# Attention and output projection in one block, with the projection's first halves formed in the attention's last steps

## What was changed

The projection is no longer a block of its own: its instructions follow the attention's on each engine, with semaphores in place of the meeting of all engines. Its buffers and the second feed-forward part's inputs are given places under buffers of the attention (`Late`). The first group's weight halves and the first chunk's multiplication and halves move into the attention's last steps (`j` from `PER + 1` to `PER + 6`, last turn only; the pipeline's last step of TensorE is `PER + 8`). The first loads are issued in another order. In each turn the projection issues all matmuls with the results' upper half before those with the lower half, and waits for the lower half after the first of them.

```diff
+class Late:
+    def __init__(self, nc, sems, at, keys):
+        ...
+        w, o = REP * L * 4, 512 // S * P * 4
+        small = at + 2 * KC * HK * D * 4
+        sums = small + (LATE_SMALL + 31) // 32 * 32
+        split = sums + KB * T * 4
+        self.w_hi, self.w_lo = ([place(f"op_w{h}{q}", [P, REP, L], at + (2 * q + i) * w, F32R) for q in range(2)]
+                                for i, h in enumerate(("hi", "lo")))
+        self.o_hi, self.o_lo = ([place(f"op_o{h}{q}", [P, 512 // S, P], (keys + i * o, split + i * 2 * 2 * NKEY * 4)[q], F32R)
+                                 for q in range(2)] for i, h in enumerate(("hi", "lo")))
+        self.att = place("att", [P, KB, T], sums)
+        self.x_hi = place("f1_x_hi", [P, KB, T], at, F32R)
+        self.inputs = Inputs(nc, None, sems, "1", small)
+        ...

 def attention(...), sync:
-            e.dma_start(w_raw[:, :, :], dram["wo"][0:REP, :, :].rearrange("h d o -> d h o")).then_inc(s_w, 16)
             part = o_raw.shape[2]
+            e.wait_ge(s_lo, (B - 1) * (UB // 2))
             for c in range(2):
                 for q in range(2):
                     e.wait_ge(s_ot[q], 32 * (c + 1) * part // 2 + 32)
+                e.dma_start(ri_b[:, c, :], ri_rows(ri_d, 0, c)).then_inc(s_or[c], 16)
                 e.dma_start(o_raw[:, c, :, :], o_t[c * part:(c + 1) * part, :, 0:P].rearrange("b d x -> d b x")).then_inc(s_or[c], 16)
-            e.wait_ge(s_lo, (B - 1) * (UB // 2))
-            for c in range(2):
-                e.dma_start(ri_b[:, c, :], ri_rows(ri_d, 0, c)).then_inc(s_or[c], 16)
+                if c == 0:
+                    e.dma_start(w_raw[:, :, :], dram["wo"][0:REP, :, :].rearrange("h d o -> d h o")).then_inc(s_w, 16)

 attention, vector:
+                if isinstance(u, int) and PER + 1 <= j < PER + 5:
+                    if j == PER + 1:
+                        e.wait_ge(s_or[0], 32)
+                    n = 512 // S // 4
+                    part = slice((j - PER - 1) * n, (j - PER) * n)
+                    o = o_raw[:, 0, part, :].rearrange("p b x -> p (b x)")
+                    ins = e.tensor_tensor(o, o, ri_b[:, 0, part.start * P:part.stop * P], ALU.mult)
+                    if j == PER + 4:
+                        ins.then_inc(s_on, 1)
+                if isinstance(u, int) and PER + 3 <= j < PER + 3 + REP:
+                    r = j - PER - 3
+                    e.wait_ge(late.s_whi, r + 1)
+                    e.tensor_tensor(late.w_lo[0][:, r, :], w_raw[:, r, :], late.w_hi[0][:, r, :].bitcast(F32),
+                                    ALU.subtract).then_inc(late.s_wlo, 1)
+                if isinstance(u, int) and j == PER + 6:
+                    e.wait_ge(late.s_ohi, 1)
+                    e.tensor_tensor(late.o_lo[0][:, :, :], o_raw[:, 0, :, :], late.o_hi[0][:, :, :].bitcast(F32),
+                                    ALU.subtract).then_inc(late.s_olo, 1)
             ...
             steps(e, step)
-            for c in range(2):
-                e.wait_ge(s_or[c], 32)
-                o = o_raw[:, c, :, :].rearrange("p b x -> p (b x)")
-                e.tensor_tensor(o, o, ri_b[:, c, :], ALU.mult).then_inc(s_on, 1)
+            e.wait_ge(s_or[1], 32)
+            o = o_raw[:, 1, :, :].rearrange("p b x -> p (b x)")
+            e.tensor_tensor(o, o, ri_b[:, 1, :], ALU.mult).then_inc(s_on, 1)

 attention, scalar:
+                if isinstance(u, int) and PER + 2 <= j < PER + 2 + REP:
+                    if j == PER + 2:
+                        e.wait_ge(s_w, 16)
+                        e.wait_ge(s_nw, (B - 1) * 2)
+                    r = j - PER - 2
+                    e.activation(late.w_hi[0][:, r, :], w_raw[:, r, :], ACT.Copy).then_inc(late.s_whi, 1)
+                if isinstance(u, int) and j == PER + 5:
+                    e.wait_ge(s_on, 1)
+                    e.wait_ge(s_lo, B * UB // 2)
+                    e.activation(late.o_hi[0][:, :, :], o_raw[:, 0, :, :], ACT.Copy).then_inc(late.s_ohi, 1)

 output_projection, gpsimd (the first group's share falls away):
+        e.wait_ge(s_nw, 2 * B)
+        e.wait_ge(s_copied, 2 * B + 1)
         inputs.clear(e)
-                halve(0, 0)
         halve(1, 1)

 output_projection, tensor:
+            if isinstance(u, int) and u == 0:
+                e.wait_ge(s_max, B * HK)
+            if isinstance(u, int) and u == 1:
+                e.wait_ge(s_copied, 2 * B + 1)
+            e.wait_ge(s_ohi, u + 1)
+            wait(e, s_acc, (u - 1) * KB)
+            for ob in range(KB):
+                cols, out = slice(ob * P, (ob + 1) * P), ps[:, bank + ob, :]
                 for r in range(REP):
-                    e.wait_ge(s_olo, u + 1)
-                    wait(e, s_acc, (u - 1) * KB)
-                    for ob in range(KB):
-                        for r in range(REP):
-                            cols, x = slice(ob * P, (ob + 1) * P), slice(r * S, (r + 1) * S)
-                            out = ps[:, bank + ob, :]
-                            e.matmul(out, w_hi[:, par, r, cols], o_hi[:, q, :, x], start=(r == 0), stop=False)
-                            e.matmul(out, w_hi[:, par, r, cols], o_lo[:, q, :, x], start=False, stop=False)
-                            last = e.matmul(out, w_lo[:, par, r, cols], o_hi[:, q, :, x], start=False, stop=(r == REP - 1))
-                    last.then_inc(s_mm, 1)
+                    x = slice(r * S, (r + 1) * S)
+                    e.matmul(out, w_hi[par][:, r, cols], o_hi[q][:, :, x], start=(r == 0), stop=False)
+                    e.matmul(out, w_lo[par][:, r, cols], o_hi[q][:, :, x], start=False, stop=False)
+                if ob == 0:
+                    e.wait_ge(s_olo, u + 1)
+                for r in range(REP):
+                    x = slice(r * S, (r + 1) * S)
+                    last = e.matmul(out, w_hi[par][:, r, cols], o_lo[q][:, :, x], start=False, stop=(r == REP - 1))
+            last.then_inc(s_mm, 1)

 build:
+                late = Late(nc, sems, place, place - 4 * (KT_SIZE + QK_SIZE) + 2 * KT_SIZE)
                 ...
-        with last:
-            second_in = Inputs(nc, last, last, "1")
-            att = last.enter_context(nc.sbuf_tensor("att", [P, KB, T], F32))
-            output_projection(nc, ps, dram, o_t, ri_d, att, results, second_in)
-            raw.close()
+                output_projection(nc, block, sems, ps, dram, o_t, ri_d, results, late, attended)
+            last.close()
```

More of the change, by code:

```diff
@@ L407, with __init__, sb @@
 class Inputs:
-    def __init__(self, nc, ctx, sems, tag, side=None):
-        sb = lambda n, s: ctx.enter_context(nc.sbuf_tensor(f"f{tag}_{n}", s, F32, side=side))
+    def __init__(self, nc, ctx, sems, tag, at=None):
+        def sb(n, shape):
+            if at is None:
+                return ctx.enter_context(nc.sbuf_tensor(f"f{tag}_{n}", shape, F32))
+            x = nc.alloc_sbuf_tensor_at(f"f{tag}_{n}", shape, F32, offset=self.end)
+            self.end += (math.prod(shape[1:]) * 4 + 31) // 32 * 32
+            return x
+        self.end = at
         self.w = sb("w", [P, KB, L])
@@ L432, in load, with ffn @@
         e.dma_start(self.lb[:, :], dram[lb_n]).then_inc(self.s_b, 16)
-def ffn(nc, block, sems, ps, dram, inputs, tag, act, src, out, scaling, cst, resid, route, hw, halves=None, weights=None):
+def ffn(nc, block, sems, ps, dram, inputs, tag, act, src, out, scaling, cst, resid, route, hw, halves=None, weights=None, upper=None):
     NB = T // 512
@@ L448, in ffn @@
         a_hi, a_lo = (sb(n, [P, KB, E * R], F32R) for n in ("a_hi", "a_lo"))
-        x_hi, x_lo = halves if halves else (sb(n, [P, KB, T], F32R) for n in ("x_hi", "x_lo"))
+        x_hi, x_lo = halves if halves else (upper, sb("x_lo", [P, KB, T], F32R))
         lgt, wexp = (sb(n, [P, 512]) for n in ("lgt", "wexp"))
@@ L980, in project @@
         return s_proj, s_stage, s_t, s_qr, stores
+LATE_SMALL = 4 * (KB * (L + E * R + S) + L + KB)
 class Early:
@@ L1023, in load, with place, attention @@
         e.dma_start(self.page[:, :], src).then_inc(self.s_in, 16)
-def attention(nc, block, sems, ps, dram, cst, k_t, qk_t, v_own, o_t, ri_d, keys, results, early, projected):
+class Late:
+    def __init__(self, nc, sems, at, keys):
+        def place(n, shape, offset, d=F32):
+            return nc.alloc_sbuf_tensor_at(n, shape, d, offset=offset)
+        w, o = REP * L * 4, 512 // S * P * 4
[9 more added lines that the diff above has]
+        self.inputs = Inputs(nc, None, sems, "1", small)
+        self.end = split
+        self.s_whi, self.s_wlo, self.s_ohi, self.s_olo = (sems.enter_context(nc.semaphore("op_" + n)) for n in ("whi", "wlo", "ohi", "olo"))
+def attention(nc, block, sems, ps, dram, cst, k_t, qk_t, v_own, o_t, ri_d, keys, results, early, projected, late):
     UB = HK
@@ L1328, in _ @@
             steps(e, step)
+        return s_max, s_nw, s_o
 def ri_rows(ri_d, g, c):
@@ L1335, in ri_rows, with output_projection @@
     return row.rearrange("o b x -> o (b x)").broadcast_to([P, n * P])
```

(161 more changed lines are left out.)

## The program it belongs to

```python
# x: 64 sequences of 32 tokens, 512 wide; 32 query heads, 8 key heads, D = 128
q = _rope(_rmsnorm(x @ Wq.T)); k = _rope(_rmsnorm(x @ Wk.T)); v = x @ Wv.T
k_all = concatenate([k_cache[block_table], k])      # 512 cached keys and 32 own
v_all = concatenate([v_cache[block_table], v])
scores = einsum('bqhd,bkhd->bhqk', q, k_all) / sqrt(D)     # masked beyond the cached length
o = einsum('bhqk,bkhd->bqhd', softmax(scores), v_all).reshape(bsz, seqlen, HQ * D)
att = einsum('bse,de->bsd', o, Wo)
x = x + ffn(att, ...)     # base product, top-2 of 8 low-rank experts
```

## Baseline

| what | value |
|---|---|
| time, median of 3 | 2462.75 us (2462.73 to 2462.99) |
| profiled execution | 2461.88 us, span 2460.1 us |
| PE busy | 2399.5 us, 98% of the span |
| DVE busy | 1886.4 us, 77% |
| ACT busy | 1321.3 us, 54% |
| POOL busy | 721.8 us, 29% |
| mean granted TensorE clock | 0.993 |

### Profiler output for the unedited kernel

How to read it: one execution, slowest core, us unless ns; L and a number is a source line. 1 busy time by engine, 2 the same in 40 slices (tenths; PEclk the granted TensorE clock), 3 DMA queues, 4 the chain that set the end, 5 groups by cost and what they waited for, 6 DMA issues and landing times. The chain is left out here.

```text
span 2460.1 us, 54004 instructions
## 1 busy us (share of the span) xinstructions
PE 2399.5 (98%) x16104; PEld 2165.2 (88%) x16104; DVE 1886.4 (77%) x3312; ACT 1321.3 (54%) x3758; POOL 721.8 (29%) x714
## 2 busy tenths in 40 slices
PE   4999999999999999999999999999999989999999
PEld 4888777787777999999999999999999987777777
DVE  7559999999951788888888888888888866665653
ACT  2335555555543677777777777777777751111120
POOL 1106666666641122222222222222223221231100
PEclk8999999999999999999999999999999999999999
DMA  8732333333347688888888888888888886656522
GB/s 311 257 120 86 94 98 94 99 110 98 94 135 247 216 287 284 305 300 280 298 302 290 282 301 298 286 290 300 299 279 297 301 272 212 228 189 213 195 69 103
DMA packets 434117, 542.36 MB, mean 220 GB/s; under 512 B 36980, under 2 KB 350100, under 8 KB 429460
## 3 DMA queue, kind: packets, MB, share of 16 engines
q1 hardware_dynamic: 390724, 394.24, 48.5%
q0 software_dynamic: 36864, 134.23, 16.1%
q10 hardware_dynamic: 6480, 13.26, 1.5%
HBM read 440.59 MB, written 101.01 MB: 220 GB/s over the span
## 5 line engine op out<-in xcount | busy, mean ns | idle before, releaser
L1262 DVE CUSTOM_DVE_ANT_0 at_sm<-ps,at_mask 128x544 f32<-128x544 f32 x512 | 370.2, 723 | 234.8 <-PE ps L1175 224.2
L1208 PE MATMUL ps<-at_pt,at_v_raw 128*128 128x128 f32 x4096 | 541.9, 275 | 1.3 <-issue 1.3
L1208 PEld LDWEIGHTS ps<-at_pt,at_v_raw 128*128 128x128 f32 x4096 | 498.4, 192 | 1.6 <-issue 1.5
L1308 ACT ACTIVATE at_pt<-ps 128x512 f32<-128x512 f32 x512 | 305.8, 597 | 297.8 <-PE ps L1184 287.4
L935 POOL TENSOR_TENSOR pr_m<-pr_qn,tb 128x256 f32<-128x256 f32 x320 | 332.0, 1057 | 308.5 <-DVE pr_qn L904 293.3
L1321 ACT ACTIVATE at_pr<-at_sm,at_nm 128x544 f32<-128x544 f32 x512 | 383.8, 750 | 15.4 <-DVE at_nm L1262 11.5
L1255 DVE TENSOR_TENSOR at_k_lo<-shared,at_k_hi 128x1088 fp32r<-128x1088 f32 x256 | 326.0, 1273 | 0.0
L755 PE MATMUL ps<-pr_hi,xh 128*128 (+1 forms) x768 | 317.7, 414 | 5.7 <-DVE pr_qn L904 4.9
L1133 POOL DMA_INDIRECT at_v_raw<-v_cache,at_idx x256 | 277.6, 1084 | 114.1 <-issue 62.2
L1184 PE MATMUL ps<-constants,at_pr 128*128 128x128 f32 x2048 | 306.5, 272 | 0.0
L757 PE MATMUL ps<-pr_hi,xl 128*128 (+1 forms) x768 | 303.3, 395 | 0.0
(11 more groups left out here) (236 smaller groups left out, 4355.4 us busy)
## 6 DMA issues: line engine op xcount, KB each, us to landing
shared<-k_t SPq DMA_DIRECT2D x1024, 128.0 KB, 4.5
qk_t<-pr_stage SPq DMA_DIRECT2D x160, 256.0 KB, 2.3
shared<-qk_t SPq DMA_DIRECT2D x64, 512.0 KB, 8.0
o_t<-at_ot SPq DMA_DIRECT2D x64, 512.0 KB
o_raw<-o_t SPq DMA_DIRECT2D x32, 1024.0 KB, 6.0
shared<-ri_d SPq DMA_DIRECT2D x32, 1024.0 KB, 8.1
f_w<-wqkv SPq DMA_DIRECT2D x12, 1024.0 KB, 5.8
s_k_in<-k_cache SPq DMA_DIRECT2D x16, 512.0 KB, 7.9
```

The lines of the kernel that those rows point to most:

```text
L1208: e.matmul(sums(w, k), v_raw[:, q, c, g * D:(g + 1) * D], pt[:, jj % 4, c * P:(c + 1) * P], start=(k == 0 and c == 0), stop=False, skip_gr ...
L1262: e.tensor_tensor_reduce(out=halves(sm[:, r, :]), in0=ps[:, 2 * r:2 * r + 2, 0:W], in1=halves(mask[:, q, :]), scale=-SC, scalar=3e38, op0= ...
L1308: e.activation(pt[:, jj % 4, :], ps_w(jj % 2), ACT.Copy).then_inc(s_pt, 1)
```

## A guess before measuring

TensorE was taken to bound the kernel, with one large hole between attention and projection. Hole 8.0 plus clock 1.9, less slip 1.0 and semaphores 0.2, gave 8.7 us back: 2454.1 us, range 2451.7 to 2458.0.

## On the chip

The kernel needs nearly the same time, 0.34% less.

The changed kernel takes 2454.34 us (median of 8) against 2462.87 us (median of 8): ratio 0.9966, 95% interval 0.9956 to 0.9975, so it is 8.5 us faster, with 6.2 to 10.8 us inside the interval. The profiled execution took 2452.79 us, with a span of 2451.0 us, 9.1 less than before.

A forecast was written before the change was run, and what follows sets the result against it.

The forecast's parts named there:

- one large hole: TensorE between attention and projection: idle 8.05 us before the first projection product at 2012.22 us; closing it gives 8.0 us.
- The clock, 1.9 us: Behind the hole, 2010 to 2020 us: granted clock 0.69, 25 products take 7.78 us instead of 5.9, about 1.9 us.
- The slip, 1.0 us: Attention's end: ScalarE's last small copy starts two us late behind weight and result copies; last attention products slip by 1.0.
- The number of products stays.: TensorE's products: the change leaves their number as it was; the sum has no term for them.
- The feed-forward block keeps its boundary and its products.: The stage behind the projection: its boundary and products stay unchanged; the sum has no term for it.
- No second hole: Projection's start: VectorE's lower half ends near 2006 us while eight products of upper halves run, so TensorE does not wait.
- The loads, "should do": First loads, from 1977.15 us: three of 1 MB must land before ScalarE copies weights, in some 19 us, which should do.
- the strongest way to the other side: Late loads or copies hold up exponentials; attention stalls 5 to 10 us, clock falls again: 2463 us; chance of slower 0.03.
- the 0.2 for semaphore steps: Deduction of 0.2 us for semaphore steps, taking the expected gain from 8.9 to 8.7 us.

## Afterwards

### Why the prediction was right

**What bounds.** It said that TensorE bounds the kernel and that its one large hole lies between attention and projection. That held. The main cause of the measured gain (2462.87 to 2454.34 us) is that this hole closed: TensorE waited 8.05 us before and 0.38 us after, and the first projection matmul came 7.65 us earlier, measured from a common point (the start of the same attention products, 13 us ahead of the last ones, in each trace). The prediction was 2454.1 us.

**It takes both parts.** With the block boundary gone but the halves formed behind the attention, the kernel took 2460.36 us and TensorE waited 4.65 us for ScalarE; with the halves early but the boundary kept, 2461.32 us and a wait of 3.62 us for the meeting of the engines, at which VectorE was last with a multiplication for the second chunk. The kernel before took 2462.05 us beside these two, which their intervals of some 2 us don't tell apart from them. By one trace each, from the common point to the next block, the parts alone gain 1.5 and 2.6 us, both together 7.9. They don't add up, because whichever stays leaves a hole of several microseconds on TensorE, with a clock that falls behind it; and each of them carries the 1.5 us that the new order of matmuls costs, told below. The prediction took both together and did not tell their shares.

**The clock, 1.9 us.** The prediction priced the fallen clock behind the hole at 1.9 us and had it come back. The step was right: the projection took 2.2 us above 32 undisturbed turns before and 0.4 after, so 1.8. Waits of 8.05, 4.65 and 3.62 us at this place were followed by a lower clock, one of 1.09 us was not, in both kernels that had it. In the kernel before, the granted clock was 0.50 from 2010 to 2015 us and the projection's first matmuls started 0.43 us apart, against 0.24 at 1.00. The Trainium skill, "TensorE: Matmul & The Clock Gate", section "What's actually happening", describes a gate with two levels, 1.2 and 2.4 GHz, that activity opens and idleness closes; the two granted clocks, 0.50 and 1.00, and the two distances agree with it.

**The slip, 1.0 us.** The prediction had the small copy of ScalarE, for which the last attention products wait, two microseconds late behind the early halves, and the products 1.0 late. The mechanism was right, and the copy was 1.8 us late (from the common point it began at 11.23 us before and at 13.03 after). It stood behind the result's upper half, which took 1.91 us and ended at 2002.5, and the attention's last products waited 0.38 us for it. The size was off: from the common point to these products it was 12.81 us before and 13.36 after, a slip of 0.55.

**"The number of products stays."** This is a step that failed. The number did stay, but the price of one did not: a turn of 48 matmuls went from 11.356 to 11.403 us, 1.5 us over 32 turns, which the sum had at zero. With the old order of matmuls put back alone a turn took 11.363 us; with the new order kept and only its wait moved to the head, 11.403. So it is the order (eight matmuls that alternate between the weights' upper and lower half, then four with the upper half), not the wait and not the new places of the buffers. Why this order is dearer isn't known, and what the 0.007 us between 11.356 and 11.363 (0.2 over 32 turns) comes from is open too.

**"The feed-forward block keeps its boundary and its products."** It does, and the sum had it at nothing, but the block got dearer as well: from its first base product to its last matmul it took 67.51 us before, 68.56 in the changed kernel, and 68.54 to 68.57 in the five variants of it, 1.05 us more. TensorE waits for nothing there in either, and the granted clock is 1.00; what differs is where the buffers lie (the change moves the block's inputs and upper halves). No run moved them back alone, so the cause is not shown. In the profiled execution the loss was hidden by luck: behind the block's boundary, where TensorE waits 2.85 us with or without the change, the clock stayed up and gave 1.3 us, as in one more of the seven traces; in the other five, that of the kernel before among them, it fell.

**No second hole.** The prediction had the result's lower half done while eight products of upper halves run. Right: it was done at 2004.85 and wanted at 2005.65. But the new order bought nothing on balance. It hides a wait of 1.1 us once and pays 1.3 us over the turns: with the old order the kernel took 2453.82 us, and from the common point to the next block both took 382.4 us.

**The loads, "should do".** The prediction gave the loads some 19 us to land before ScalarE copies the weights. Right, and closer than the words say: the weights landed at 1994.9 (17.2 us from issue) and ScalarE read them at 1995.14. What the prediction named as the strongest way to the other side, a late load in front of the attention's own work, is real: with the loads in their old order VectorE waited 6.06 us, TensorE 3.63, and the kernel took 2462.59 us. So the new order of the loads is a condition of the gain.

**The sum.** It had 8.0 for the hole and 1.9 for the clock, less 1.0 and 0.2, 8.7 in all. Measured to the next block: 7.65 for hole and slip together and 1.8 for the clock, less 1.5 for the turns, 7.9. The slip was set too high by 0.45 and the turns too low by 1.5, and nothing is seen of the 0.2 for semaphore steps: the first projection matmul started 0.91 us after the last group of attention products, as the matmuls behind such a group did before (0.90). Behind it stand the 1.05 us lost in the feed-forward block and, in this execution, the 1.3 from its boundary. The medians differ by 8.5 with an interval of 6.2 to 10.8 us, within which all these sums lie. In the profiled execution another 0.9 us was gained ahead of the change, which isn't its doing. That the forecast of 2454.1 came within 0.3 us of the median is partly luck: 2.5 us of dearer matmuls were left out, two small deductions were too high, and single executions of the changed kernel lie 3 us apart.

### What to carry to other kernels

Where the busiest engine has a hole between two stages, list every engine that must arrive and what each still does: removing the boundary and moving the work were worth 1.5 and 2.6 us alone and 7.9 together, up to the next block. Work that is put into the last steps of a pipeline stands in front of that pipeline's own work on its engine, so its loads must have landed, with time to spare: one that came 6 us late left 1.7 of these 7.9 us. And an order of matmuls that hides a wait once should be priced over every turn in which it is used, by the period of a steady turn, which resolves 0.05 us where the time of the kernel scatters by 3. The same holds for stages behind that only got their buffers moved: compare them between two instructions that both kernels have, and not by the span alone, in which 1.05 us lost and 1.3 gained by the clock all but cancelled.

### What the runs showed of the hardware

- The order of matmuls of one shape (128x512 moving, a weight load for each) changed their rate by 0.4%: 0.2367 us each where two matmuls with the same weights follow each other and the third has others, 0.2376 where eight alternate between two halves of the weights and four follow with the upper half, at a granted clock of 1.00. The Trainium skill, "TensorE: Matmul & The Clock Gate", section "Wait — 56ns, not 53.3ns?", has 215.7 ns from start to start for 512 columns at full clock; these matmuls, on fp32r halves read in blocks of 32 columns, took 236.6 at best (11.356 us for 48 in the kernel before), and for them the measured figure goes.
- The same wait was followed by either clock. At the next boundary TensorE waited 2.84 or 2.85 us in all seven traces; the 32 small matmuls behind it took 5.2 to 5.3 us in five of them and 3.64 in two (the changed kernel and the one with the old order of matmuls).
- The same matmuls of the feed-forward block took 67.51 us with the buffers at their old places and 68.54 to 68.57 in six kernels with the new ones, at a granted clock of 1.00. That the places are the cause is likely but not shown.
- Executions differ ahead of the change: the common point of the attention lay between 1986.81 and 1991.96 us in the seven traces, 5 us apart, so spans alone do not resolve a microsecond at the border.
